# Recurrence in (place, head) order with 32-wide tiles, norm scale and shift in ScalarE's PSUM copies, group mean taken off by a centring matmul

**Profiler page.** One profiled execution on the slowest core, in us unless ns is written; L12 is line 12 of the kernel. 1 busy time (PEld: TensorE's weight loads), 2 busy tenths in 40 slices (PEclk: granted clock), 3 DMA queues, 4 the chain that ended last, 5 costly groups with the idle time before them and its releaser, 6 DMA issues. The chain is left out here.

```text
span 882.7 us, 13164 instructions
## 1 busy us (share of the span) xinstructions
PE 780.8 (88%) x4755; PEld 323.9 (37%) x4755; DVE 721.9 (82%) x1256; ACT 524.9 (59%) x1033; POOL 184.5 (21%) x267
## 2 busy tenths in 40 slices
PE   5199999999999999999999999999869988966878
PEld 4022332332222322222222222222245666755666
DVE  7699889999898999898999999992077769957766
ACT  3202888887887888887888878889721221020132
POOL 3210232012221110221201000007024434343200
PEclk9655999999999999999999999999967999977999
DMA  8415412400502110220040000000000000000001
GB/s 318 131 38 181 129 21 87 57 3 1 111 1 88 28 30 1 87 27 2 1 58 1 2 1 1 1 1 1 1 1 0 1 1 1 0 1 0 1 0 49
DMA packets 26620, 32.33 MB, mean 37 GB/s; under 512 B 4013, under 2 KB 23482, under 8 KB 26554
## 3 DMA queue, kind: packets, MB, share of 16 engines
q1 hardware_dynamic: 26392, 31.47, 13.8%
q10 hardware_dynamic: 162, 0.00, 0.0%
HBM read 22.15 MB, written 1.05 MB: 26 GB/s over the span
## 5 line engine op out<-in xcount | busy, mean ns | idle before, releaser
L896 DVE TENSOR_REDUCE max_part<-p_ring 128x1 f32<-128x512 f32 x768 | 477.5, 684 | 35.2 <-PE p_ring L681 28.2
L835 ACT ACTIVATE probs<-p_sc 128x512 f32<-128x512 f32 (+1 forms) x832 | 432.5, 604 | 77.5 <-PE p_sc L711 76.3
L681 PE MATMUL p_ring<-k_t,q_t 48*128 48x512 bf16 (+1 forms) x1024 | 274.1, 350 | 22.9 <-DVE max_part L896 5.8
L711 PE MATMUL p_sc<-q_t,k_t 51*128 51x512 bf16 (+1 forms) x832 | 233.1, 382 | 1.9 <-DMA q_t<-max_t 0.6
L733 PE MATMUL p_pv<-probs,v_aug 128*32 128x512 f32 (+1 forms) x1664 | 221.6, 605 | 0.7 <-ACT probs L835 0.5
L711 PEld LDWEIGHTS p_sc<-q_t,k_t 51*128 51x128 bf16 (+1 forms) x832 | 63.8, 96 | 212.9 <-ACT probs L835 162.0
L681 PEld LDWEIGHTS p_ring<-k_t,q_t 48*128 48x128 bf16 x1024 | 68.3, 95 | 138.3 <-DVE max_part L896 110.3
L513 POOL TENSOR_TENSOR max_split<-neg_max,zeros 128x16 bf16<-128x16 f32 x16 | 3.5, 221 | 250.6 <-DVE neg_max L906 250.6
L733 PEld LDWEIGHTS p_pv<-probs,v_aug 128*32 128x32 f32 (+1 forms) x1664 | 32.8, 108 | 51.7 <-ACT probs L835 35.1
L1531 DVE TENSOR_TENSOR_SCAN states<-w_all,states,kv_in 128x256 f32<-128x256 f32 x64 | 48.6, 830 | 0.3
L550 POOL CAST k_part<-kv_t 64x512 bf16<-64x512 f32 (+1 forms) x39 | 21.0, 539 | 131.5 <-ACT kv_t L818 112.4
(11 more groups left out here) (167 smaller groups left out, 699.9 us busy)
## 6 DMA issues: line engine op xcount, KB each, us to landing
mask<-in_mask_Bx1xSxS_ff_dram SPq DMA_DIRECT2D x4, 1601.0 KB, 9.1
ctx_nat<-in_ctx_dram SPq DMA_DIRECT2D x12, 512.0 KB, 6.1
k_t<-k_part SPq DMA_DIRECT2D x36, 100.1 KB
q_t<-q_part SPq DMA_DIRECT2D x48, 64.0 KB
probs<-in_mask_Bx1xSxS_ff_dram SPq DMA_DIRECT2D x1, 1601.0 KB, 17.2
w_nat<-in_mask_Bx1xSxS_ff_dram SPq DMA_DIRECT2D x1, 1601.0 KB, 21.6
k_t<-k_part SPq DMA_DIRECT2D x48, 25.0 KB
x_bat<-in_x_dram SPq DMA_DIRECT2D x4, 256.0 KB, 2.8
```

The costliest lines, as they stand in the source:

```text
L681: mm = pe.matmul(out[:, at:at + s1 - s0], q_t[rows, batch % 2, u, h, lt * P:(lt + 1) * P], k_t[rows, batch % 2, u, s0:s1], start=True, sto ...
L711: mm = pe.matmul(out, k_t[rows, batch % 2, u, t * P:t * P + r], q_t[rows, batch % 2, u, heads, :], start=True, stop=not masked)
L835: act.activation(probs[0:r, t_buf(u, t), score_tile(j), :], slot("exp", batch, u, (t, j))[0:r, :], ACT.Exp).then_inc(exp_done, 1)
L896: ins = dve.tensor_reduce(max_part[:, lt, half, hh, k:k + 1], sc, AX.X, ALU.max)
```

**Old kernel.**

| | before |
|---|---|
| median of 3 runs | 884.81 us |
| profiled execution | 884.51 us, span 882.7 us |
| TensorE matmuls busy | 780.8 us (88%) |
| VectorE busy | 721.9 us (82%) |
| ScalarE busy | 524.9 us (59%) |
| GpSimd busy | 184.5 us (21%) |
| mean granted TensorE clock | 0.934 of full speed |

**Reference program.**

```python
# layer 0: x = layernorm(attention(x, ctx) @ Wo + bo + x) * gamma + beta     (S2 = 1601)
# layer 1, C = 256, H = 32 heads, S = 8 places a head
xa = _ln(x, ln1_w, ln1_b)
sx = shifted(xa) - xa
m* = tanh((xa + sx * maa_x) @ maa_w1) @ maa_w2          # five mixes
x* = xa + sx * (maa_* + m*)                             # w, k, v, r, g
w = exp(-exp(time_decay + tanh(xw @ decay_w1) @ decay_w2))
r, k, v = xr @ Wr.T, xk @ Wk.T, xv @ Wv.T;  g = silu(xg @ Wg.T)
def step(s, inp):
    k_l, v_l, w_l, r_l = inp
    a = k_l[..., :, None] * v_l[..., None, :]
    out = jnp.einsum('bhs,bhst->bht', r_l, faaaa * a + s)
    s_new = a + w_l[..., None] * s
    return (s_new, out)
y = scan(step)
gm = jnp.mean(y, axis=-1, keepdims=True)                # over the 8 places of a head
gv = jnp.mean((y - gm) ** 2, axis=-1, keepdims=True)
y = ((y - gm) * jax.lax.rsqrt(gv + EPS)).reshape(B, L, C) * gn_w + gn_b
x = x + y * g @ Wo.T
xc = _ln(x, ln2_w, ln2_b)                               # then the channel mix: fWk, fWr, fWv
x = x + sigmoid(xr2 @ fWr.T) * (jnp.square(jax.nn.relu(xk2 @ fWk.T)) @ fWv.T)
```

**Modification.** Channels of the recurrence are put in the order place * 16 + head within each half, so that a pair of places is a block of 32 partitions. The projections' weights, `Wo`, the decay weights, the vectors `time_decay`, `faaaa`, `gn_w`, `gn_b` and the first state are brought into that order. The spread takes one 32-row tile of TensorE for each block, the sum one 32-column tile. The two norms' scale and shift move from VectorE to ScalarE; the group mean is taken off by a matmul with identity minus averaging matrix, whose result ScalarE copies and squares.

```diff
-        pairs.append((held["s0"][:, :, b, :],
-                      a["ctx"][b, 2:2 + HD, :].rearrange("r c -> (r c)").rearrange("(j p t) -> p j t", j=CT, t=HD)))
+        for j in range(CT):
+            pairs.append((held["s0"][:, j, b, :],
+                          a["ctx"][b, 2 + j * HD // CT:2 + (j + 1) * HD // CT, :].rearrange("r c -> (r c)")
+                          .rearrange("(h s t) -> s h t", s=HD, t=HD)))
...
# GpSimd, ahead of the second part: selectors in the new order, and
+                for q in range(2):
+                    pool.tensor_scalar(gather[:, q, NH // 2 * q:NH // 2 * (q + 1)], heads[:, 0, :], 1.0, None, ALU.mult)
+                pool.tensor_scalar(eighth, heads, 1.0 / HD, None, ALU.mult).then_inc(selector_step, 1)
+                pool.tensor_tensor(center, ident_f[:], eighth.rearrange("p s h -> p (s h)"), ALU.subtract)
+                for to, of, n in ((wo_h, held["w_nat"][:, TURNED.index("Wo")].rearrange("p j c -> p (j c)"), CT * CT),
+                                  (decay_h[0:DD], held["decay_w2"][:], CT), (vec_h[0:CT * len(VECTORS)], held["vec_nat"][:], 1)):
+                    pool.tensor_copy(to.rearrange("p (n s h) -> p n s h", n=n, s=HD), of.rearrange("p (n h s) -> p n s h", n=n, s=HD))
...
# TensorE
                 def spread_values(n):
                     b, j = n // CT, n % CT
-                    for i in range(HD // 2):
-                        out = next_bank("spread", 4 * n + i)
-                        for t in range(2):
-                            mm = pe.matmul(out[:, t * L:(t + 1) * L], spread[:, 2 * i + t].rearrange("p h s -> p (h s)"), v_all[:, j, b, :],
-                                           start=True, stop=True)
-                        mm.then_inc(full["spread"], 1)
+                    outs = [next_bank("spread", 4 * n + i) for i in range(HD // 2)]
+                    for q in range(2):
+                        for i in range(HD // 2):
+                            block = slice(32 * i, 32 * (i + 1))
+                            mm = pe.matmul(outs[i][:, q * L:(q + 1) * L], spread[block, q].rearrange("p s h -> p (s h)"), v_all[block, j, b, :],
+                                           start=True, stop=True, tile_position=(32 * i, 0))
+                            if q:
+                                mm.then_inc(full["spread"], 1)
...
                     out = next_bank("sum", n)
-                    for t in range(HD):
-                        mm = pe.matmul(out[:, 0:L], gather[:, t].rearrange("p h s -> p (h s)"), read[n % 2][:, t, :],
-                                       start=(t == 0), stop=(t == HD - 1))
+                    for q in range(2):
+                        for i in range(HD // 2):
+                            mm = pe.matmul(out[32 * i:32 * (i + 1), 0:L], gather[:, q, :], read[n % 2][:, 2 * i + q, :],
+                                           start=(q == 0), stop=(q == 1), tile_position=(0, 32 * i))
...
-                    pe.matmul(out, eighth.rearrange("p h s -> p (h s)"), xxx[:, :, b, :], start=True, stop=True).then_inc(full["mean"], 1)
+                    pe.matmul(out, center, xxx[:, :, b, :], start=True, stop=True).then_inc(full["mean"], 1)
...
# ScalarE
+                        if n < MIXES - 1:
+                            ins = act.activation(w_t[:, n].rearrange("p j (o s h) -> p (j o) h s", o=CT, s=HD),
+                                                 ps[:].rearrange("p (q h s) -> p q h s", h=NH // 2, s=HD), ACT.Copy)
...
+                def turned(name, b, weight, bias):
+                    for _, ps in each(name, b):
+                        for j in range(CT):
+                            ins = act.activation(xa_t[:, j, b, 1:], halves(ps)[:, j, :], ACT.Identity, scale=col(weight, j), bias=col(bias, j))
+                        ins.then_inc(done[name], 1)
...
                 def mean(b):
-                    act.wait_ge(done["mean"], b + 1)
-                    act.activation(r_all[:, :, b, :], k_all[:, :, b, :], ACT.Square).then_inc(squared, 1)
+                    for _, ps in each("mean", b):
+                        act.activation(k_all[:, :, b, :], halves(ps), ACT.Copy)
+                        act.activation(r_all[:, :, b, :], halves(ps), ACT.Square).then_inc(done["mean"], 1)
...
# VectorE
-                            ins = dve.tensor_scalar(xa_t[:, j, b, 1:], halves(ps)[:, j, :], col(weight, j), col(bias, j), ALU.mult, ALU.add)
...
-                    dve.wait_ge(done["sum"], CT * (b + 1))
-                    for _, ps in each("mean", b):
-                        dve.tensor_tensor(k_all[:, :, b, :], xxx[:, :, b, :], halves(ps), ALU.subtract).then_inc(done["mean"], 1)
```

More of the change, by code:

```diff
@@ L203, in build @@
         mixing(nc, sem, held, loads_in, out)
-N_LOADS = 10 + len(TURNED) + len(VECTORS) + 2 * B
+N_LOADS = 10 + len(TURNED) + len(VECTORS) + 3 * B
 def load_second_part(eng, held, loads_in, a):
@@ L243, in selectors_in @@
     selectors, at = [], 0
[L244 to L248, removed]
+    for shape in ([2, HD, NH // 2],
+                  [2, 32],
+                  [HD, NH // 2],
+                  [HD, NH // 2],
+                  [1], [CT * C], [C], [P], [P]):
         size = 1
@@ L253, in selectors_in @@
         if len(shape) == 3:
-            view = view.rearrange("p (t h s) -> p t h s", t=shape[0], h=shape[1])
+            view = view.rearrange("p (q s h) -> p q s h", q=shape[0], s=shape[1])
         elif len(shape) == 2:
-            view = view.rearrange("p (h s) -> p h s", h=shape[0])
+            view = view.rearrange("p (s h) -> p s h", s=shape[0])
         selectors.append(view)
@@ L560, in _ @@
                         split(batch, *n)
-                spread, gather, heads, eighth, eps_col = selectors_in(held)
+                spread, gather, heads, eighth, eps_col, wo_h, decay_h, vec_h, center = selectors_in(held)
                 pool.wait_ge(prep_done, len(PREP) * (B - 1) + CTX_USED)
-                for m, v in ((spread, 0.0), (gather, 1.0), (heads, 1.0)):
-                    pool.memset(m, v).then_inc(selector_step, 1)
+                for m in (spread, gather, heads):
+                    pool.memset(m, 0.0).then_inc(selector_step, 1)
@@ L566, in _ @@
                 pool.memset(eps_col, EPS1)
[L567 to L580, removed]
@@ L581, in _ @@
-                pool.affine_select(out=gather, in_=gather, compare_op=ALU.is_equal, fill=0.0, base=0,
-                                   pattern=[[1, HD], [0, NH // 2], [-1, HD]], channel_multiplier=0)
-                pool.tensor_scalar(eighth, heads, 1.0 / HD, None, ALU.mult)
+                done = 3
+                for m, pattern, every in ((spread, [[-NH // 2, 2], [0, HD], [-1, NH // 2]], 32), (heads, [[0, HD], [-1, NH // 2]], NH // 2)):
+                    for base in range(0, P, every):
+                        pool.wait_ge(selector_step, done)
+                        pool.affine_select(out=m, in_=m, compare_op=ALU.not_equal, fill=1.0, base=-base,
+                                           pattern=pattern, channel_multiplier=1).then_inc(selector_step, 1)
+                        done += 1
@@ L948 @@
 CHUNKS = CT * B
-ROUNDS_OF = {"turn_w": (1, "act"), "turn_vec": (1, "act"), "turn_o": (1, "act"), "out0": (1, "dve"), "turn_x": (1, "dve"),
+ROUNDS_OF = {"turn_w": (1, "act"), "turn_vec": (1, "act"), "turn_o": (1, "act"), "out0": (1, "dve"), "turn_x": (1, "act"),
              "mix": (1, "act"), "dec1": (1, "act"), "dec2": (1, "act"), "own": (1, "dve"), "spread": (HD // 2, "dve"), "sum": (1, "dve"),
-             "mean": (1, "dve"), "var": (1, "act"), "inverse": (1, "dve"), "out1": (1, "dve"), "turn_c": (1, "dve"), "fk": (1, "act"),
+             "mean": (1, "act"), "var": (1, "act"), "inverse": (1, "dve"), "out1": (1, "dve"), "turn_c": (1, "act"), "fk": (1, "act"),
              "fr": (1, "act"), "fv": (1, "dve")}
@@ L1060, in mixing @@
         read_ready = sem("read_ready")
-        squared = sem("squared")
         inverted = sem("inverted")
@@ L1180, in turn_w @@
                         for j in range(CT):
-                            mm = pe.transpose(out[:, j * C + jo * P:j * C + (jo + 1) * P], held["w_nat"][:, k, jo, j * P:(j + 1) * P], ident[:])
+                            rows_in = wo_h[:, jo * C:(jo + 1) * C] if TURNED[k] == "Wo" else held["w_nat"][:, k, jo, :]
+                            mm = pe.transpose(out[:, j * C + jo * P:j * C + (jo + 1) * P], rows_in[:, j * P:(j + 1) * P], ident[:])
                     mm.then_inc(full["turn_w"], 1)
@@ L1187, in turn_vec @@
                     pe.transpose(out[:, 0:V], held["vec_nat"][:], ident[0:V, 0:V])
+                    pe.transpose(out[:, V + 2 * B * CT:2 * V + 2 * B * CT], vec_h[0:V, :], ident[0:V, 0:V])
                     for j in range(CT):
@@ L1238, in dec2 @@
                     for j in range(CT):
-                        mm = pe.matmul(out[:, j, :], held["decay_w2"][:, j * P:(j + 1) * P], dec[0:DD, b * L:(b + 1) * L], start=True, stop=True)
```

(64 more changed lines are left out.)

2 lines of the change are left out of this document (added).

**Predicted.** In the second part neither TensorE (busy about 213 of 243 us) nor VectorE (178 us) was a full bound; the last chain passes between them. 15 us from TensorE and 5 us from VectorE: 884.8 to about 865 us, range 852 to 878.

**Outcome.** New time over old: 0.9946, so faster.

The changed kernel takes 881.5 us (median of 20 runs, 876.76 to 883.55), the kernel before 886.4 us (20 runs, 881.87 to 888.3). The ratio is 0.9946, with a 95% interval of 0.9932 to 0.9960: 4.9 us faster, a quarter of the 20 us that were forecast, and outside the range. The profiled execution has a span of 881.7 us, TensorE busy 754.2 us (780.8 before), VectorE 712.3 us (721.9 before), and a mean granted clock of 0.908 (0.934 before).

A forecast was written before the change was run, and what follows sets the result against it.

The forecast's parts named there:

- some 28 us: Second part, last chain: seven or eight spread and sum stretches; at 1.1 us each about 19 us go, 15 us counted.
- 10.6 us: Second part: 7.9 us of norm copies and 2.7 us of mean subtraction leave VectorE for ScalarE; 5 us counted.
- handing over costs about the same latency: Norm copies and mean subtraction: moving them from VectorE to ScalarE was to leave the handover latency about the same.
- strongest way to the other side: Projections: TensorE idles more, its clock stays low; with row tiles not overlapping, end near 888 us; chance of slower 0.05.
- 35 us and not 41: Spread and sum on TensorE: about 2.6 us off sixteen times, 41 us of TensorE.
- Row tiles overlap as column tiles do: Spread: assumed that four 32-wide row tiles run side by side, about 1.1 us a chunk instead of 3.7.
- The selectors stayed off the path: Ahead of the second part: the extra selector work sits in GpSimd's idle time.
- The direction was right: Whole kernel: chances 0.88 faster, 0.07 within half a per cent, 0.05 slower.
- 5.3 to 8.1 us: Second part: VectorE's scans take this per chunk, stay, and become the next limit, so not all of the saving falls.

**Why the prediction was wrong.**

**The main cause.** In the recurrence VectorE's queue sets the pace, with the waits that hang on it, and not TensorE's work, so most of the time that the tiles take off TensorE was waiting time already. TensorE's spread and sum matmuls fell from 61.2 to 26.3 us, but VectorE had waited only 1.7 us for spreads and 2.6 us for sums, and the kernel became 4.9 us faster (886.4 to 881.5 us). With the scans taken out of both kernels, which frees 48.6 us of VectorE, the same change brings 16.4 us (856.15 to 839.76 us). And with 25 us of extra matmuls put into the changed kernel's recurrence, its last scans started no later than 0.13 us (120.94 us after VectorE's first own-term product instead of 120.81).

**The step that failed.** The prediction took the spread and sum stretches on the chain that ended last, some 28 us, as time that shorter matmuls give back, and so put 15 us into its sum. The chain names what came last at each step. It does not say by how much. The spread at 752.30 us is on the chain with 3.67 us, and VectorE's last product waited 0.17 us for it:

```profile
755.99 0.69 DVE L1525 TENSOR_TENSOR kv_in<-bank,k_all 128x512 f32<-128x512 f32 x1 [0.17 <-PE bank L1252]
```

The rest of those 3.67 us ran beside VectorE's own work. The right term was VectorE's wait for these matmuls, 4.3 us in all before the change, of which 2.9 us were still there after it. With the tiles alone the kernel took 882.83 us against 887.06 us, 4.2 us less (1.8 to 6 us by the interval). In the traces the tiles took 1.9 to 2.4 us off the stretch from VectorE's first own-term product (the write of `sx` from `v_all`) to its last write of the output.

**Where the rest went.** Into TensorE's idle time. Behind the first spread, 2.47 us shorter, the idle time ahead of the next projection grew from 3.00 to 5.24 us, because that projection waits for a mix that VectorE takes up only after its scans. TensorE's work in the 140 us from 700 us on fell from 114.4 to 88.3 us, and VectorE's stayed at 107 us. There are serial parts on other engines too: before and after, VectorE waited 12 us for the `own` matmul between 700 and 845 us, and about 8.5 us for the variance. The tiles don't shorten those.

**The work taken off VectorE.** The prediction credited 10.6 us and let 5 us through. VectorE's busy time in the second part fell by 8.8 us (178.47 to 169.69), and without any tile the kernel took 884.5 us against 887.06 us, 2.6 us less. Ahead of the recurrence this part of the change paid: from the end of attention to VectorE's first own-term product it took 62.7, 62.8 and 63.1 us in the three traces with the copies on VectorE, and 59.8 us in three of the four with them on ScalarE. The fourth took 63.25 us, with projections on the low clock that the last section names. Of these 3 us, 0.84 us are a shorter way from the transpose to the mix matmul (4.78 to 3.94 us); much of the rest is matmuls that met the full clock instead of the low one, as the first decay matmul with 1.08 us instead of 1.97. In the recurrence and behind it 0.9 to 1.3 us came back as waits in ScalarE's queue. These are VectorE's waits over the whole second part, before and then after:

```profile
DVE k_all L1554 <- PE bank L1285: 0.5, 1, 0.5
```

```profile
DVE k_all L1564 <- PE bank L1290: 5.9, 2, 3.6
...
DVE sx L1488 <- ACT xa_t L1386: 4.1, 3, 1.5
```

ScalarE now does a norm's copies ahead of the widening of the inverse deviation that the matmul of L1290 needs (L1285 before), and so VectorE waits 5.9 us for that matmul instead of 0.5 us. The step "handing over costs about the same latency" failed here; it held at the first norm. By medians, with the tiles alone, copies and mean left on VectorE, the ratio to the kernel before is 0.9955; with these moved and no tiles 0.9968. Their intervals, about 2 us to either side, overlap each other and that of the whole change, so the shares of the 4.9 us are not settled more finely than that.

**The clock.** The prediction's strongest way to the other side was a clock that falls as TensorE idles. It did fall, to 0.54 between 800 and 820 us where it had been 0.74, and the spread there took 2.09 us instead of the 1.15 us of one at full clock; that is part of why TensorE lost 35 us and not 41. It took back a part and not the bulk: VectorE's three longest waits for a spread or a sum after the change (0.74, 1.20 and 1.00 us) fall on matmuls at the low clock, and at full clock they would be some 2.5 us shorter, an estimate from these rows. This is also why VectorE waits no less for spreads than before (1.9 us, 1.7 before). No run restored the clock in those matmuls, so the exact share stays open: the extra matmuls in TensorE's idle time raised the granted clock from 0.60 to 0.87 between 800 and 840 us, but the spreads that VectorE waited for still took 2.09 us. The Trainium skill's page "TensorE: Matmul & The Clock Gate" (The HAM clock gate) says that the throttled state is the default and that activity releases it; by that, idling brings it back, and the trace agrees, as the mean clock fell from 0.934 to 0.908 when TensorE's work fell by 26.6 us.

**What held.** Row tiles overlap as column tiles do: 16 instructions of 256 columns in 1.15 us at full clock, forecast as 1.1. The Trainium skill, "TensorE: Matmul & The Clock Gate" (Packing small matmuls — row/col tiling), has four 32-row tiles of 512 columns at 3.07 times the speed; here 3.62 to 1.15 us is 3.1 times, so the trace agrees. The selectors stayed off the path: GpSimd still idled 20.01 us ahead of the second part, 18.95 before. The direction was right. The prediction's readings hold in the main: its "some 28 us" on the chain are seven stretches of 27.8 us together, and its "5.3 to 8.1 us" for a chunk's scans are 5.25 to 8.09 us on the same chain.

**What to carry to other kernels.**

Before you price a shorter stage by its time on the chain, read how long its consumer waited for it: that wait, and not the stage's duration, is the first estimate of what a faster stage can bring. Look too at the consumer's waits for what stands behind the stage in the same queue, as these can shrink with it; here they did not (12.1 and 12.2 us for the `own` matmul). Then ask what the consumer does next; if its own queue is full, take work off it first: here, without the scans, the same change paid three times as much (16.4 us against 4.9). A copy moved to a less busy engine also moves into that engine's order, and what stands behind it there is delayed.

**What the runs showed of the hardware.**

VectorE can stand still inside an instruction while GpSimd works. Its product of two SBUF operands, 0.69 us elsewhere, took 3.04 and 3.78 us when GpSimd's 4.15 us product ran. VectorE's row and GpSimd's, after the change:

```profile
806.02 3.04 DVE L1566 TENSOR_TENSOR k_all<-k_all,g_all 128x512 f32<-128x512 f32 x1 [1.16 <-ACT k_all L1417]
```

```profile
804.37 4.15 POOL L1129 TENSOR_TENSOR read<-states,r_all 128x2048 f32<-128x2048 f32 x1 [4.54 <-DVE states L1547]
```

GpSimd ends at 808.52 us and VectorE 0.54 us later; at 827.55 us it is the same, with ends at 830.79 and 831.33 us. A group of eight scans takes 5.25 us, but 8.08 us where it starts beside such a product. The products that VectorE reads from PSUM are not stretched: four of them from 795.22 us on took 2.47 us beside a GpSimd product, as they do elsewhere. The Trainium skill's "GPSIMD Engine Reference" (Specifications) names SBUF interfaces shared with VectorE, with contention for instructions with two SBUF inputs; the trace agrees, and here the contention came out as a wait until GpSimd had ended. Such time counts as busy, so part of the VectorE work that bounds this kernel is GpSimd's.

The clock also makes single profiles differ ahead of the recurrence. In the run without tiles the first output projection fell on the low clock and took 5.84 us instead of 3.72, and one projection 3.66 instead of 1.99, so that the first stretch took 63.25 us where the changed kernel, with the same instructions there, took 59.78. A 3 us difference in that stretch of one profile is no evidence by itself; the other six traces, three of each kind, agree to 0.4 us within their kind.
